# Per-sequence part of a two-layer decoder: context products moved, elu rewritten, sums in halves, new orders

**Profile.** How to read it: one execution, slowest core, us unless ns; L and a number is a source line. 1 busy time by engine, 2 the same in 40 slices (tenths; PEclk the granted TensorE clock), 3 DMA queues, 4 the chain that set the end, 5 groups by cost and what they waited for, 6 DMA issues and landing times.

```text
span 2015.1 us, 37567 instructions
## 1 busy us (share of the span) xinstructions
PE 1388.9 (69%) x14598; PEld 1065.2 (53%) x14598; DVE 1346.3 (67%) x2684; ACT 640.3 (32%) x1482; POOL 207.5 (10%) x401
## 2 busy tenths in 40 slices
PE   1775777568757876786678677867775555569990
PEld 1664565456545655564556455645664444436660
DVE  3877786768676867786677777777867566633332
ACT  2233423332342234323523252334223422223330
POOL 0010001000100000000000000100010036410006
PEclk9786778678767865786688568857785576679995
DMA  9800000000000000000000000000000023111114
GB/s 349 269 1 1 1 13 1 1 2 12 1 1 13 1 1 1 13 2 0 1 13 1 1 1 13 1 1 1 2 1 0 34 95 133 52 61 58 59 50 126
DMA packets 47742, 70.10 MB, mean 35 GB/s; under 512 B 4737, under 2 KB 42049, under 8 KB 46017
## 3 DMA queue, kind: packets, MB, share of 16 engines
q1 hardware_dynamic: 44480, 59.08, 8.7%
q0 software_dynamic: 3072, 8.39, 1.2%
HBM read 36.40 MB, written 31.06 MB: 33 GB/s over the span
## 4 chain that ended last, share of the span: by engine, by line
issue 66%; PE 16%; DVE 9%; POOL 6%; ACT 2%; SPq 1%; DMA 0%; POOLq 0%; DVEq 0%; ACTq 0%
PE ps L859 11%; POOL rstd L1270 2%; PE ps L863 2%; POOL experts L763 1%; SPq L814 1%; POOL rstd L1269 1%; DVE experts L635 1%; PE ps L451 1%; PE ps L961 1%; ACT big L1194 1%; PE ps L378 1%; PE ps L424 0%; DVE ptf L1436 0%; DVE st L1510 0%; ACT experts L491 0%
## 5 line engine op out<-in xcount | busy, mean ns | idle before, releaser
L1194 ACT ACTIVATE big<-ps,st 128x128 f32<-128x128 f32 x768 | 206.1, 405 | 176.7 <-DVE st L1512 176.7
L961 PE MATMUL ps<-ident,big 128*128 128x128 f32 x1024 | 193.9, 355 | 83.6 <-ACT big L1194 63.3
L961 PEld LDWEIGHTS ps<-ident,big 128*128 128x128 f32 x1024 | 161.7, 186 | 107.2 <-ACT big L1194 77.7
L1200 ACT ACTIVATE ptf<-ps 128x1024 f16<-128x1024 f32 x128 | 131.9, 1041 | 105.4 <-PE ps L961 104.2
L1436 DVE TENSOR_TENSOR ptf<-ps,ptf 128x1024 f16<-128x1024 f32 x128 | 152.6, 1219 | 17.5 <-ACT ptf L1200 17.4
L1510 DVE TENSOR_REDUCE st<-ps 128x8 f32<-128x1024 f32 x96 | 117.0, 1219 | 69.8 <-PE ps L859 69.8
L1269 POOL TENSOR_TENSOR rstd<-mv,eps 128x1 f32<-128x1 f32 x80 | 15.2, 189 | 1409.5 <-DVE mv L1327 1409.5
L859 PE MATMUL ps<-wo,qhl 128*128 128x256 f32 x512 | 145.6, 451 | 0.0
L859 PEld LDWEIGHTS ps<-wo,qhl 128*128 128x128 f32 x512 | 116.1, 232 | 22.6 <-issue 0.6
L863 PE MATMUL ps<-k_h,qhl 32*128 32x64 f16 x2048 | 82.3, 227 | 48.8 <-issue 33.8
L859 PE MATMUL ps<-experts,ptf 128*128 x468 | 109.7, 385 | 0.0
(11 more groups left out here) (316 smaller groups left out, 3445.8 us busy)
## 6 DMA issues: line engine op xcount, KB each, us to landing
scratch<-mixT SPq DMA_DIRECT2D x10, 1920.0 KB, 16.7
big<-in_gu SPq DMA_DIRECT2D x8, 1024.0 KB, 5.0
ptf<-scratch SPq DMA_DIRECT2D x39, 128.0 KB, 2.0
scratch<-ptf SPq DMA_DIRECT2D x39, 128.0 KB, 1.7
kf<-in_dn SPq DMA_DIRECT2D x8, 512.0 KB, 5.9
...
```

What stands on the lines that cost most here:

```text
L961: m = pe.transpose(ps_f(u, j // 4, P, (j % 4) * P), big[u][:, j * P:(j + 1) * P], ident[:])
L1194: m = f(big[u][:, c], ps_all[u][:, c], ACT.Exp, scale=scale, bias=st32[u][:, 3, j:j + 1])
L1200: f(pt_h[u][:, c], ps_all[u][:, c], ACT.Copy).then_inc(sig(f"pt{n}h{h}", u), 1)
```

**Timings so far.**

- median of 3 runs: 2018.16 us (2017.08 to 2021.89)
- the profiled execution: 2016.88 us, its span 2015.1 us
- mean granted TensorE clock: 0.751 of full
- the loop over pairs, with lead-in and lead-out: 35.8 to 1605.2 us of the span
- one turn of the loop: 194.4 us

**Computes.**

```python
x = x + L0_attn(layernorm(x))            # 32 query heads, 8 kv heads of 64, window of 32, rope, sinks
x = x + L0_xattn(layernorm(x), ctx)      # 16 heads of 16; q and k get an rms norm
x = x + L0_ffn(layernorm(x))             # router over 64: softmax, top 8, sums of expert biases
x = x + L1_attn(layernorm(x))            # 32 query heads of 8, 8 kv heads, and a memory branch
x = x + L1_xattn(layernorm(x), ctx, ctx) # scores summed over all sequences
x = x + L1_ffn(layernorm(x))             # 8 experts, 2 per token

# L1_attn, memory branch
sigma_q = elu(q); a_mem = sigma_q @ memory / (sigma_q @ memory_norm)
out = a_dot * (1 - w) + a_mem * w
# L1_xattn: Q = x Wh, K = ctx Wh, V = ctx Wh; masked.sum over sequences, then A V, group norm, gate, out
```

**Change tried.**

- The key and value products of the cross attention and the two context products of the last cross attention (K and V of `L1_xattn`) leave `a7` and `mx1`. They form a TensorE stage of their own, `kv1`, after the output projection, into PSUM banks 2 and 3. ACT (`kvm`) copies that K over `cT` and V to `vall`; DVE (`kvv`, `kvp`) takes key and values of the cross attention. Keys are packed and transposed (`pkk`) in front of the queries.
- The elu of the memory branch: `elu(x) = max(x, 0) + (exp(m) + 1) * tanh(m / 2)` with `m = min(x, 0)`. ACT makes Exp and Tanh, DVE two fused operations. The minimum and the packing read PSUM, without a copy first.
- Weighted sums (`pv`, `a50` to `a53`) wait for one half of the probabilities at a time; the copies of layer 0's sums and the projection go by halves too (`o0a`, `o0c`, `o0b`, `o0d`).
- In the router the transposed weights are not normalised: the reciprocal multiplies the result. The memory weight is multiplied into `mem` once at the start. The residual adds and the copy of x to `xall` come after the signal or statistics that others wait for.
- All four orders are written anew, and `turn` starts at 0 for both sequences, since both now have stages in the lead-in.

```diff
 TENSOR_TURN = """
-1:a31 1:a32 0:a0 1:a33 0:a1a 0:a1b 0:a1c 0:a20 1:T00 1:T01 0:a21 0:a22 0:a23 1:a50 1:a51 1:a52 1:a53 0:a3m
...
+1:a61 1:kv1 0:T00 1:tr1 0:T01 1:a7 0:a50 0:a51 1:pkk 0:a52 0:a53 1:pk1 0:a60 1:c10 1:c11 0:a61 1:T10 1:T11
...
 VECTOR_TURN = """
-0:l0 0:n0 1:s00 0:a0v 1:s01 0:k0 1:n00 1:n01 0:v0 0:k0l 1:l00 1:l01 0:q1 0:q2 0:q3 0:q4 0:ql0 0:ql1 1:o0b
...
+0:a0v 1:q1 0:k0 1:q2 1:q3 1:q4 1:ql0 1:ql1 0:v0 0:k0l 0:q1 1:s00 0:q2 0:q3 0:q4 0:ql0 0:ql1 1:s01 1:n00 1:n01
...
             def weighted0(u, kvl):
+                if kvl % 2 == 0:
+                    W(f"pt0l{kvl // 2}", u)
                 if kvl == 0:
-                    W("pt0", u)
                     W("v0", u)
+                if kvl % 2 == 0:
                     apart(pe)
...
-                if half == 0:
-                    W("o0a", u)
-                    W("o0b", u)
-                for t in range(8 * half, 8 * half + 8):
-                    m = mm(ps_f(u, 0, DM), qhl[u][:, t * P:(t + 1) * P], wo[:, t, :], t == 0, t == 15)
+                W(f"o0a{half}", u)
+                W(f"o0b{half}", u)
+                for n in range(8 * half, 8 * half + 8):
+                    t = (n % 2) * 8 + half * 4 + n % 8 // 2
...
             def a7(u):
                 W("xT1", u)
-                for i, src in enumerate((xT, cT, cT)):
-                    o = ps_f(u, i // 2, DM, (i % 2) * DM)
+                for k in range(KT_):
+                    m = mm(ps_f(u, 0, DM), xT[u][:, k, :], wx[:, 0, k, :], k == 0, k == KT_ - 1)
+                m.then_inc(sig("qkv1", u), 1)
+
+            def of_context(u):
+
+                for i in range(2):
                     for k in range(KT_):
-                        m = mm(o, src[u][:, k, :], wx[:, i, k, :], k == 0, k == KT_ - 1)
-                m.then_inc(sig("qkv1", u), 1)
-
-            def pack_transposes(u, name, ready, nk):
-                W(ready, u)
-                for j in range(8):
-                    pe.transpose(psb(u, 0)[:, j * P:(j + 1) * P], qp[u][:, j * P:(j + 1) * P], identb[:])
-                for j in range(nk):
-                    m = pe.transpose(psb(u, 1)[:, j * P:(j + 1) * P], kp[u][:, j * P:(j + 1) * P], identb[:])
+                        mm(ps_f(u, 2, DM, i * DM), cT[u][:, k, :], wx[:, 1 + i, k, :], k == 0, k == KT_ - 1)
+                for h in range(2):
+                    mm(ps_f(u, 3, P, h * P), wh[:, h, :], cT[u][:, h, :], True, True)
+                    m = mm(ps_f(u, 3, P, 256 + h * P), cT[u][:, h, :], wh[:, h, :], True, True)
+                m.then_inc(sig("kv1", u), 1)
+
+            def pack_transposes(u, b, packed, n):
+                for j in range(n):
+                    m = pe.transpose(psb(u, b)[:, j * P:(j + 1) * P], packed[u][:, j * P:(j + 1) * P], identb[:])
                 return m
+
+            def queries1(u):
+                W("pk1", u)
+                pack_transposes(u, 0, qp, 8).then_inc(sig("qkT1p", u), 1)
+
+            def keys1(u):
+                W("pk1k", u)
+                pack_transposes(u, 2, kp, 8).then_inc(sig("kT1p", u), 1)
...
-            def pv(u, name, ready, tiles, vp):
+            def pv(u, n, half, tiles, vp):
                 nkh, dv = vp[0][u].shape[1:3]
-                W(ready, u)
-                for j in range(16):
+                W(f"pt{n}l{half}", u)
+                for j in range(8 * half, 8 * half + 8):
...
-                    mm(ps_f(u, 0, P, h * P), wh[:, h, :], xT[u][:, h, :], True, True)
-                    mm(ps_f(u, 0, P, 256 + h * P), wh[:, h, :], cT[u][:, h, :], True, True)
-                    m = mm(ps_f(u, 1, P, 256 + h * P), cT[u][:, h, :], wh[:, h, :], True, True)
+                    m = mm(ps_f(u, 0, P, h * P), wh[:, h, :], xT[u][:, h, :], True, True)
                 m.then_inc(sig("mixqkv", u), 1)
             def a32(u):
                 W("mixqkv_out", u)
                 for h in range(2):
-                    m = mm(ps_f(u, 2, P, h * P), big[u][:, 256 + h * P:256 + (h + 1) * P],
-                           big[u][:, h * P:(h + 1) * P], True, True)
+                    m = mm(ps_f(u, 2, P, h * P), cT[u][:, h, :], big[u][:, h * P:(h + 1) * P], True, True)
                 m.then_inc(sig("mixs", u), 1)
...
-                f(af2[u], af2[u], ACT.Tanh, scale=0.5).then_inc(sig("sge", u), 1)
+                f(grown[u], af2[u], ACT.Exp)
+                f(slope[u], af2[u], ACT.Tanh, scale=0.5).then_inc(sig("sge", u), 1)
             def a31(u):
                 W("mixqkv", u)
-                f(big[u][:, 0:512], ps_f(u, 0), ACT.Copy).then_inc(sig("mixqkv_out", u), 1)
+                f(big[u][:, 0:DM], ps_f(u, 0, DM), ACT.Copy).then_inc(sig("mixqkv_out", u), 1)
+
+            def of_context(u):
+                W("kv1", u)
+                f(cT[u][:].rearrange("p k t -> p (k t)"), ps_f(u, 3, DM), ACT.Copy)
+                apart(act)
+                f(vall[:].rearrange("p (i u) h d -> p i u (h d)", u=2)[:, bass.ds(turn[u], 1), u, :],
+                  ps_f(u, 3, DM, DM)[:, None, :], ACT.Copy)
...
             def l0(u):
                 dve.wait_ge(sig(f"x_in{u}"), turn[u] * 32 + 32)
-                link(tt(xr[u][:], xin[u][:], rows[:, BO, :], ALU.add))
                 stats(u, 0, xin[u][:])
+                mark(tt(xr[u][:], xin[u][:], rows[:, BO, :], ALU.add))
...
-                last = tt(pt_l[u][:, c], ps_all[u][:, c], pt_h[u][:, c], ALU.subtract)
-                if h == 0:
-                    mark(last)
-                else:
-                    S(u, last, f"pt{n}")
-
-            def a5(u):
-
-                W("pv0", u)
-                mark(cp(by_token(qhl[u][:])[:, :, 2, :], by_block(u)[:, :, 2, :]))
-                S(u, cp(by_token(qhl[u][:])[:, :, 3, :], by_block(u)[:, :, 3, :]), "o0b")
+                S(u, tt(pt_l[u][:, c], ps_all[u][:, c], pt_h[u][:, c], ALU.subtract), f"pt{n}l{h}")
+
+            def a5(u, half):
+
+                W("pv0" if half else "pv0a", u)
+                S(u, cp(by_token(u, 2 * half + 1), by_block(u, 2 * half + 1)), f"o0b{half}")
...
-                S(u, tt(kvf[u][:, 0, :], ps_f(u, 0, DM, DM), rows[:, KB, :], ALU.add), "k1f")
-                link(tt(kvf[u][:, 1, :], ps_f(u, 1, DM), rows[:, VB, :], ALU.add))
+
+            def of_context(u):
+
+                W("kv1", u)
+                S(u, tt(kvf[u][:, 0, :], ps_f(u, 2, DM), rows[:, KB, :], ALU.add), "k1f")
+                mark(tt(kvf[u][:, 1, :], ps_f(u, 2, DM, DM), rows[:, VB, :], ALU.add))
+
+            def values1(u):
+
+                own.wait()
...
                 W("rle", u)
-                link(dve.reciprocal(sm[u][:, 8:9], sm[u][:, 8:9]))
-                link(ts(l0_, l0_, sm[u][:, 8:9], None, ALU.mult))
                 apart(dve)
                 link(dve.max(sm[u][:, 0:8], l0_))
                 apart(dve)
                 link(dve.match_replace(l1_, sm[u][:, 0:8], l0_, 0.0))
+                S(u, tt(l0_, l0_, l1_, ALU.subtract), "rw")
+                mark(dve.reciprocal(sm[u][:, 8:9], sm[u][:, 8:9]))
                 link(red(sm[u][:, 9:10], sm[u][:, 0:8], AX.X, ALU.add))
-                S(u, tt(l0_, l0_, l1_, ALU.subtract), "rw")
+                link(tt(sm[u][:, 9:10], sm[u][:, 9:10], sm[u][:, 8:9], ALU.mult))
+                mark(stt(xr[u][:], xn[u][:], sm[u][:, 9:10], xr[u][:], ALU.mult, ALU.add))
...
-                link(tt(xr[u][:], ps_f(u, 0, DM), xr[u][:], ALU.add))
-                link(stt(xr[u][:], xn[u][:], sm[u][:, 9:10], xr[u][:], ALU.mult, ALU.add))
+                link(stt(xr[u][:], ps_f(u, 0, DM), sm[u][:, 8:9], xr[u][:], ALU.mult, ALU.add))
                 stats(u, 3, xr[u][:])
             def a19(u):
                 W("qkv3", u)
-                mark(cp(qf[u], ps_f(u, 0, DM)))
-                mark(cp(kvf[u][:, 0, 0:64], ps_f(u, 0, 64, DM)))
+                S(u, ts(af2[u], ps_f(u, 0, DM), 0.0, None, ALU.min), "sgm")
+                pack(u, qp[u][:], ps_f(u, 0, DM), 32, DHM, "hlhl")
+                pack(u, kp[u][:, 0:256], ps_f(u, 0, 64, DM), NHM, DHM, "hhll")
                 pack_values(u, vp3, ps_f(u, 0, 64, DM + 64))
-                own.wait()
-                S(u, ts(af2[u], qf[u], 0.0, None, ALU.min), "sgm")
-                pack(u, qp[u][:], qf[u], 32, DHM, "hlhl")
-                pack(u, kp[u][:, 0:256], kvf[u][:, 0, 0:64], NHM, DHM, "hhll")
             def a19e(u):
-                tmp = big[u][:, 4 * DM:5 * DM]
                 W("sge", u)
-                link(ts(tmp, af2[u], -0.5, 0.5, ALU.mult, ALU.add))
-                link(dve.reciprocal(tmp, tmp))
-                mark(ts(af[u][:], qf[u], 0.0, None, ALU.max))
-                link(tt(tmp, tmp, af2[u], ALU.mult))
-                S(u, tt(af[u][:], af[u][:], tmp, ALU.add), "pk3")
+                link(stt(grown[u], grown[u], 1.0, slope[u], ALU.add, ALU.mult))
+                S(u, stt(af[u][:], ps_f(u, 0, DM), 0.0, grown[u], ALU.max, ALU.add), "pk3")
...
-                link(ts(sm[u][:, 8:12], sm[u][:, 8:12], memw[:, 2:3], None, ALU.mult))
```

(16 more changed lines are left out.)

105 lines of the change are left out of this document (58 added, 47 removed).

**Outcome.** The kernel now needs 6.6% less time.

The kernel after takes 1885.36 us (median, 1884.35 to 1886.04), the kernel before 2017.63 in runs beside it: a ratio of 0.934, 95% interval 0.9327 to 0.9353. The prediction was 1893, 7.6 us too high, in a range of 1835 to 1970.

What follows compares the result with a forecast made beforehand. A turn was taken as DVE's work plus answers the other sequence's work doesn't cover; 6.0 + 9.5 = 15.5 us a turn, 8 x 15.5 = 124.0 off the 2015.1 span, plus 1.8 around it, gave 1893, range 1835 to 1970.

Steps and rivals of the forecast that it cites:

- Work: DVE instructions removed less those added: 3.0 us a sequence, 6.0 a turn, from 142.6 to 136.6 busy.
- tiny multiplication: A small DVE operation that the change adds, priced at 0.23 us a sequence.
- Answers: DVE's uncovered waits for other engines' results, group by group: 10.6 us a turn less, scaled to 9.5.
- Scaling by 0.9: Uncovered answers before summed to 57.6 us a turn against 51.8 idle in the trace, so the saving was scaled.
- loop's branch: In layer 0 up to the scores: falls beside an answer awaited anyway; that group goes from 6.2 to 4.9.
- 3.6 us wait behind the other's projection: First cross attention score maximum, behind the other sequence's first projection half on TensorE: 3.61 us stays, nothing counted.
- ACT's new work: Exp and two PSUM copies more, half a copy less: under 1 us a sequence, uncovered at most 2 a turn.
- (a): Only the work goes; waits move to the next late answer and DVE keeps 51.8 us idle: 1969, chance 0.12.
- (b): Each sequence's chain sets the turn, DVE's saved work counts half in addition: 22 us a turn, 1841, chance 0.14.
- (c): Finer pieces keep TensorE at the lower clock throughout, taking 10.7 of the 15.5 us a turn: 1979, chance 0.06.
- (d): Unready halves in TensorE's in-order queue hold the other sequence; five new places take 18 us a turn: 2037, chance 0.06.
- (e): Nothing moves, since a time between the orders cancels: 2017, chance 0.02.

Runs made afterwards that it cites:

- whole sums: The kernel after, but every weighted sum waits for both low halves of the probabilities before its first half begins; 1939.59 us.
- the load: The kernel after with one more DVE reciprocal of 128x256 in each sequence, on a tile nothing else reads, behind a residual add; 1916.14 us.
- one place of it made by hand: The kernel after with sequence 1's cross attention scores ahead of the first half of sequence 0's output projection in TensorE's list; 1900.14 us.

**Why the prediction was right, and where not.**

**Bound.** Right: a turn is DVE's work plus uncovered answers. Work off the chain cost its full time, and delayed answers cost time with the work unchanged.

**Work.** 6.0 forecast, 7.0 measured. PSUM reads came as priced (0.68 and 0.42). The mis-sized terms: scalar_tensor_tensor with constants 0.42, not 0.485 as with a scalar from a tile (4 x 0.065 = 0.26 a turn), the tiny multiplication 0.16, not 0.23 (0.14). The other 0.6 I did not trace. Reading PSUM directly was not tried against copying first by itself.

**Answers.** 9.5 forecast, 9.9 measured, and this agreement is luck. Adding the idle time ahead of each stage over six turns gives, before to after, us a turn:

| group | forecast | measured |
|---|---|---|
| layer 0 up to the scores | 6.2 to 4.9 | 12.2 to 5.9 |
| attention output to query product | 7.6 to 4.0 | 8.5 to 4.0 |
| query to scores | 5.0 to 4.6 | 6.9 to 6.0 |
| softmax of layer 1 | 9.3 to 7.0 | 1.4 to 2.0 |
| projection, router, layer 3's product | 7.5 to 6.8 | 11.9 to 13.2 |
| memory branch | 2.8 to 2.4 | 0.4 to 1.6 |
| softmaxes of layer 3 | 14.5 to 15.3 | 7.2 to 7.3 |
| last product | 4.7 to 2.0 | 3.3 to 1.9 |

(By this count 51.9 to 41.9.) The attention output, the query, layer 3 and (with less) the last product, moved about as said. Layer 0 gave 6.3 instead of 1.3, of which 2.7 are its maxima (`s00`), behind TensorE's pauses at its own loop's end, and 1.8 the loop's end on DVE. Softmax, router and memory gave -3.1 instead of 3.4. The step that failed is the rule itself: "the uncovered part is the answer time minus the DVE work that the order puts in between". It counts neither what TensorE does ahead of an answer, its queue and its loop's end (the old orders came out 48.6 slower where it said 57 faster), nor the end of DVE's loop on its own. Scaling by 0.9 to fit the sum of before hid that: the column of before was in the trace already, and the rule has two to nearly seven times its idle time in the softmaxes (14.5 for 7.2, 9.3 for 1.4) and half of it in layer 0. Of the loop's branch I wrote that it falls beside an answer that is awaited anyway; that was right only in part. It takes 11.1 / 6 = 1.85 us of its own in the kernel before (L1337), and still 1.3 to 1.5 beyond the answer in the one after.

**Halves and orders.** The prediction priced them apart, group by group. They pay only together: 2 us and nothing alone, 50.6 both. Part of what the orders won is where two engines' loops end: DVE's now beside an awaited answer, TensorE's outside the layer 0 scores; how much of the 50.6 that is, no run takes apart.

**What stayed.** The 3.6 us wait behind the other's projection stayed, 3.8. ACT's new work cost nothing that shows: it waits for the context products (6.1 us ahead of L1252), but DVE's stages for the copies behind that wait (`0:l00`, `0:l01`) wait for nothing in the six turns, and DVE's own wait on the products is 0.9 us a turn.

**Rivals.** (a) fell to whole sums, where work stayed and idle time rose. (b) fell to the load, which it would have hidden at least by half. (c): the clock rose to 0.77, and TensorE's busy time for as many matmuls fell from 138.9 to 135.4. (d) did not outweigh the gain, since the turn got shorter; one place of it made by hand cost 14.8 us. (e) fell to the result.
